# The last group of filling products in the first attention step, moved from in front of the score products to behind the masks

## Chip, cores and metric

The kernel runs on one core of a Trainium2 chip. The metric is the device time of one execution in microseconds; less is better.

## The reference

One decoder layer on `x` (4 x 256 tokens of 128 features): cross attention with 16 heads of 8 features over a context of 4 x 512 rows, then a mixture of experts with a shared one.

```python
# attention: q = layernorm(x), k = v = ctx, 16 heads of 8
energy = einsum('nqhd,nkhd->nhqk', q, k)
energy = where(mask == 0, -1e20, energy)
attn = softmax(energy / sqrt(8), axis=3)
x = x + einsum('nhqk,nkhd->nqhd', attn, v).reshape(N, Lq, 128) @ W_out.T + b_out
# experts: 8 of 256 inner features, the best two per token, and a shared one
xt = layernorm(x)
x = x + sum_e mlp_e(xt) * combine[:, e] + mlp_shared(xt)
```

## The kernel before

The attention runs in 16 steps `n` (4 batches times 4 groups of 4 heads). Each step has 4 key tiles `u` of 128 keys. Queries and keys are split into bf16 parts that are stacked on partitions, so that one bf16 product of 51 rows gives a score in nearly full precision.

For each softmax row a maximum is needed first. It is computed on scores with the queries on partitions: `max_scores` on TensorE (L1116, four products of 512 columns for a tile, two for each half `c`), then `row_max` on VectorE (L819, one pass for each half, and a short read-out of the accumulator). This runs `LOOK = 7` tiles ahead of the scores that are used. GpSimd splits the maxima of a step into parts (`shift_parts`, L655 to L661), TensorE transposes them with the queries (`misc_op("shift")`, L1069), and ScalarE copies them back (`shift_rows`, L425), so that the score product already subtracts the maximum. Then, for each key tile, TensorE makes the scores with the keys on partitions (`scores`, L1153), adds the mask by products with an identity (`masked`, L1167), and ScalarE takes the exponential (L488). The products with the values (`values`, L1182) of step `n-1` stand behind the masks of key tiles 0 and 1 of step `n`.

Every engine's program is written out by hand, and its order is the order of the calls; engines wait for each other by semaphores. On TensorE the loop of a key tile is: waits for the shift rows and for a free bank (`scores_free`), fillers, the look-ahead products and the scores in turn, the masks, then other small work. The products for the maxima alternate between two banks, so half `c` of a tile waits until `row_max` has taken the same half of the tile before.

`fill(count)` (L1219 to L1223) makes products of an identity with itself, 256 columns wide, into a bank that nobody reads before the value products overwrite it. It waits for nothing and nothing waits for it. In step 0 there are no value products yet, and three fillers stand in front of the products of each key tile (L1261, L1262).

VectorE, beside the maxima, turns the integer masks of the next batch into bf16 (`masks`, L794) in step 1 behind the maxima of tile 11. GpSimd, behind the split of step 1's maxima, places values for three groups (`place_v`, L672, six copies) and then splits the maxima of step 2.

Of the kernel before, what the change touches and what calls it, by code (L numbers as in the profile page):

```python
# [110 lines left out]
def build(nc, x, ctxT, ctx, mask, maskT, wo, bo, gateT, gbias, ffn, cst, idb, outT, comb):  # L111
    with ExitStack() as st:
# [147 lines left out]
        def misc_ops(n, u, place):  # L260
            b, g = divmod(n, GROUPS)
            at = (g, u, place)
            ops = []
            if (u, place) == (1 if n else 2, "b") and n + 1 < STEPS:
                ops.append(("shift", n + 1))
            if b + 1 < B:
                ops += {(1, 3, "b"): [("turn", 2 * b + 2)], (3, 3, "a"): [("turn", 2 * b + 3)]}.get(at, [])
            if b:
                ops += {(1, 0, "a"): [("oT", b - 1)], (1, 1, "a"): [("wout", b - 1)], (2, 0, "b"): [("xT", b - 1)],
                        (2, 3, "a"): [("gate", b - 1)]}.get(at, [])  # L270
            if (n, u, place) == CWT0:
                ops.append(("cwT", 0))
            return ops
# [7 lines left out]
        TURN_AT = 3  # L281
# [13 lines left out]
        def _(sp):  # L295
# [90 lines left out]
            for i, (h, r, _) in enumerate(OUTPUTS[:-1]):  # L386
                c = slice(HALF * h, HALF * (h + 1))
                sp.wait_ge(ot_ok, i + 1)
                sp.dma_start(outT[r, c], xn2[r, c]).then_inc(out_done, 16)
# [644 lines left out]
        def _(pe):  # L1034
# [61 lines left out]
            def max_scores(n, w, groups=range(CG)):  # L1096
                b, g = divmod(n, GROUPS)
                i, t = divmod(w, QT)
                tile = KT * n + w
                if w == 0 and groups[0] == 0:  # L1100
                    if b == 0:
                        pe.wait_ge(k0_ok, g + 1)
                        if g < 2:
                            pe.wait_ge((k0_half, q0_half)[g], 1)
                    elif g == 0:
                        pe.wait_ge(k_stacked[b], 16 * CG * SLOTS)
                    if g % 2 == 0:
                        pe.wait_ge(q_ok, 2 * b + g // 2 + 1)
                for c in groups:
                    r = CG * tile + c  # L1110
                    ring = CG * (2 if tile < LOOK else 1)
                    if r >= ring:
                        pe.wait_ge(max_taken, r - ring + 1)
                    for part in range(CG):
                        half = RG * part
                        ins = T.matmul(ps[half:half + RG, max_bank(n, w, c), :],  # L1116
                                       rows(q_st, b, c)[:, 2 * g + i, P * t + half:P * t + half + RG],
                                       rows(k_st, b, c)[:, 2 * g + i, :], start=True, stop=True, skip_group_check=True)
                    ins.then_inc(max_scored, 1)
# [18 lines left out]
            def scores_free(n, u):  # L1138
                if u == 0:
                    pe.wait_ge(shift_ok, n + 1)  # L1140
                if (n, u) == (0, 0):
                    pe.wait_ge(k0_ok, GROUPS)
                if (n, u) == (0, 1):
                    pe.wait_ge(max_taken, CG * (LOOK - 1))
                if KT * n + u >= 2:
                    pe.wait_ge(exp_ok, KT * n + u - 1)

            def scores(n, u, c):
                b, g = divmod(n, GROUPS)
                for i in range(2):  # L1150
                    for part in range(CG):
                        half = RG * part
                        T.matmul(ps[half:half + RG, 2 * (u % 2) + c, SQ * i:SQ * (i + 1)],  # L1153
                                 rows(k_st, b, c)[:, 2 * g + i, P * u + half:P * u + half + RG],
                                 rows(q_st, b, c)[:, 2 * g + i, :],
                                 start=(i == 0), stop=False, skip_group_check=True)

            def masked(n, u):
                b, g = divmod(n, GROUPS)
                if g == 0 and u == 0:  # L1160
                    pe.wait_ge(mt_ok, b + 1)
                    pe.wait_ge(ms_in, 32 * (b + 1))
                for c in range(CG):
                    for part in range(CG):
                        half = RG * part
                        turned = (mask_t if part == c else mask_s)[b % 2][RG * c:RG * (c + 1), u, :]
                        ins = T.matmul(ps[half:half + RG, 2 * (u % 2) + c, :].rearrange("p (i q) -> p i q", i=2),  # L1167
                                       identb[RG * c:RG * (c + 1), 0, RG * c:RG * (c + 1)],
                                       turned.unsqueeze(1).broadcast_to([RG, 2, SQ]),
                                       start=False, stop=True, skip_group_check=True)  # L1170
                ins.then_inc(scored, 1)

            def values(n, tiles):

                pe.wait_ge(exp_ok, KT * n + tiles[-1] + 1)
                if tiles[0] == 0:
                    pe.wait_ge(v_placed, CG * (n + 1))
                    if n:
                        pe.wait_ge(on_ok, n)
                for u in tiles:  # L1180
                    for j in range(GH):
                        ins = T.matmul(ps[32 * j:32 * j + 32, PVB, 0:SQ], v_st[:, n % GROUPS, u, j, :],  # L1182
                                       prob[n % 2][:, u, j, :], start=(u == 0), stop=(u == KT - 1),
                                       skip_group_check=True)
                if tiles[-1] == KT - 1:
                    ins.then_inc(pv_ok, 1)

            def transpose_out(n):
                pe.wait_ge(pv_copied, n + 1)
                for t in range(QT):  # L1190
                    ins = T.transpose(ps[:, PVB, SQ + P * t:SQ + P * (t + 1)], pv_sb[:, P * t:P * (t + 1)], ident)
                ins.then_inc(pvt_ok, 1)
# [12 lines left out]
            def h1(v, tiles=range(MT)):  # L1205
                e, h = UNITS[v]
                pe.wait_ge(wl_ok, e + 1)
                pe.wait_ge(xl_ok, 2 * (h + 1))
                if v == 1:
                    pe.wait_ge(exp_ok, KT * STEPS - 1)  # L1210
                if v > 1:
                    pe.wait_ge(sil_ok, v)
                x = [xn2_p[r][:, HALF * h:HALF * (h + 1)] for r in range(2)]
                for m in tiles:
                    ins = three(H1(v) + m, w_part(v, P * m), x)
                    if m == MT - 1 or v == LAST:
                        ins.then_inc(h1_ok, 1)

            def fill(count):  # L1219

                for _ in range(count):
                    T.matmul(ps[:, PVB, 0:2 * P], identb[:, 0, :], identb[:].rearrange("p a b -> p (a b)"),  # L1222
                             start=True, stop=True)  # L1223
# [25 lines left out]
            for n in range(STEPS):  # L1249
                for u in range(KT):  # L1250
                    if (n, u) == (STEPS - 1, 0):
                        pe.wait_ge(max_taken, QT * GH * STEPS)
                        h1(0)
                    if u == TURN_AT and n:
                        transpose_out(n - 1)
                    scores_free(n, u)
                    if (n, u) == (0, 0):
                        for c in range(CG):
                            scores(n, u, c)
                        masked(n, u)  # L1260
                    if n == 0:  # L1261
                        fill(3)  # L1262
                    for c in range(CG):
                        if KT * n + u + LOOK < TILES:
                            max_scores(*divmod(KT * n + u + LOOK, KT), [c])
                        if (n, u) != (0, 0):
                            scores(n, u, 1 - c)
                    if (n, u) != (0, 0):
                        masked(n, u)
                    for op in misc_ops(n, u, "a"):  # L1270
                        misc_op(*op)
                    if u in VALUES_AT and n:
                        values(n - 1, VALUES_AT[u])
                    for op in misc_ops(n, u, "b"):
                        misc_op(*op)
# [102 lines left out]
```

## Time and profile before

| | us |
|---|---|
| median of 3 runs | 217.92 |
| lowest, highest | 217.78, 218.1 |
| the profiled execution | 217.62 |
| its span on the core | 215.8 |

| engine | busy us | share of the span |
|---|---|---|
| TensorE, products (PE) | 200.4 | 93% |
| TensorE, weight loads (PEld) | 126.3 | 59% |
| VectorE (DVE) | 164.1 | 76% |
| ScalarE (ACT) | 144.9 | 67% |
| GpSimd (POOL) | 131.7 | 61% |

The weight loads run beside the products. Starts in the timeline are those of the profiler; products overlap in the array, so the duration of one is longer than the distance to the next. The share of an engine is an average over the span; what a place costs is read from the waits there. The attention steps run until about 130 us, the experts until the end. The edited place is at 24 us.

### The profile page before, as it was taken

The page shows a single profiled execution, that of the slowest core. Times are in us where ns is not written, and L with a number is a line of the kernel's source. Part 1 is how long each engine was busy: PE and PEld are TensorE (multiplying, and loading weights), DVE is VectorE, ACT ScalarE, POOL GpSimd, SP SyncE. Part 2 cuts the span into 40 slices and gives each one's busy share as a digit, 9 for nine tenths or more (in the row PEclk, how much of TensorE's full clock was granted, in tenths as well). Part 3 has the DMA queues.
Part 4 walks back from the last instruction along what each step waited for, and adds up shares of the span by engine and source line. Part 5 has one row for each costly group of instructions (what it writes and reads, how often), then busy time and mean ns, then how long its engine had stood idle before and what let it go on. Part 6 is the DMA issues. An engine that isn't in the chain of part 4 may idle for free.

```text
span 215.8 us, 5605 instructions
## 1 busy us (share of the span) xinstructions
PE 200.4 (93%) x2166; PEld 126.3 (59%) x2166; DVE 164.1 (76%) x420; ACT 144.9 (67%) x181; POOL 131.7 (61%) x219
## 2 busy tenths in 40 slices
PE   1899899999999999999999999999989999999992
PEld 0564345454554544554544454788868888888871
DVE  4999988988798888987879901578986648667673
ACT  4772678888788797778886869469445445656541
POOL 6067996789797967936415800587804656567740
PEclk9999999999999999999999999999999999999998
DMA  6745993654008320040000003321004411422003
GB/s 195 224 99 95 284 332 127 173 98 173 3 28 235 93 90 3 0 125 6 0 3 3 0 6 103 121 49 49 2 6 147 166 53 28 142 83 66 0 0 97
DMA packets 14858, 18.91 MB, mean 88 GB/s; under 512 B 1456, under 2 KB 9456, under 8 KB 14832
## 3 DMA queue, kind: packets, MB, share of 16 engines
q1 hardware_dynamic: 14224, 18.17, 28.9%
q10 hardware_dynamic: 608, 0.39, 0.7%
q8 instruction: 17, 0.28, 0.6%
q14 instruction: 9, 0.07, 0.1%
HBM read 14.59 MB, written 0.56 MB: 70 GB/s over the span
## 4 chain that ended last, share of the span: by engine, by line
PE 68%; DVE 21%; issue 4%; ACT 3%; DMA 2%; POOL 0%; DVEq 0%; ACTq 0%
PE ps L1197 28%; PE ps L1182 15%; DVE junk L819 13%; PE ps L1116 8%; PE ps L1167 4%; PE ps L1153 4%; PE ps L1069 2%; DMA vN<-in_ctx 2%; PE ps L1061 2%; DVE g_p L983 1%; PE ps L1079 1%; DVE prob L978 1%; DVE k_st L983 1%; PE ps L1089 1%; PE ps L1073 1%
## 5 line engine op out<-in xcount | busy, mean ns | idle before, releaser
L819 DVE CUSTOM_DVE_ANT_0 junk<-ps,mask_b 128x512 bf16<-128x512 f32 x128 | 82.5, 687 | 12.2 <-PE ps L1116 11.8
L488 ACT ACTIVATE prob<-ps 128x1024 f32<-128x1024 f32 x64 | 65.5, 1026 | 21.8 <-PE ps L1167 21.7
L751 POOL TENSOR_TENSOR prob<-prob 128x512 f32<-128x512 f32 x32 | 44.6, 1412 | 38.2 <-ACT prob L506 28.5
L1116 PE MATMUL ps<-k_st,q_st 51*64 51x512 bf16 x256 | 42.9, 391 | 5.5 <-DVE rmax L819 0.8
L1197 PE MATMUL ps<-xn_p,w_p 128*128 128x512 f32 x168 | 42.8, 398 | 0.0
L1153 PE MATMUL ps<-q_st,k_st 51*64 51x256 bf16 x512 | 41.9, 278 | 0.0
L1197 PEld LDWEIGHTS ps<-xn_p,w_p 128*128 128x128 f32 x168 | 30.8, 188 | 6.9 <-issue 0.4
L1182 PE MATMUL ps<-prob,v_st 128*32 128x256 f32 x512 | 34.1, 385 | 0.2 <-ACT prob L488 0.2
L1116 PEld LDWEIGHTS ps<-k_st,q_st 51*64 51x64 bf16 x256 | 13.8, 104 | 25.7 <-issue 11.5
L506 ACT ACTIVATE prob<-ps 128x1024 f32<-128x1024 f32 x17 | 17.5, 1029 | 16.6 <-PE ps L1197 14.7
L1167 PE MATMUL ps<-mask_t,identb 64*64 64x512 bf16 x128 | 24.7, 377 | 0.0
L1167 PE MATMUL ps<-mask_s,identb 64*64 64x512 bf16 x128 | 24.7, 378 | 0.0
L1182 PEld LDWEIGHTS ps<-prob,v_st 128*32 128x32 f32 x512 | 13.5, 109 | 14.6 <-ACT prob L488 5.9
L655 POOL CAST q_wide<-rmax 128x8 bf16<-128x8 f32 x16 | 6.1, 380 | 20.3 <-DVE rmax L819 20.3
L1153 PEld LDWEIGHTS ps<-q_st,k_st 51*64 51x64 bf16 x512 | 16.3, 105 | 1.7 <-issue 1.3
L978 DVE TENSOR_TENSOR ps<-prob,ps 128x1024 f32<-128x1024 f32 x11 | 13.5, 1227 | 2.9 <-POOL prob L751 2.5
L1222 PE MATMUL ps<-identb 128*128 128x256 bf16 x48 | 8.8, 322 | 4.7 <-DMA identb<-in_idb 4.7
L1167 PEld LDWEIGHTS ps<-mask_s,identb 64*64 64x64 bf16 x128 | 12.6, 106 | 0.0
L1167 PEld LDWEIGHTS ps<-mask_t,identb 64*64 64x64 bf16 x128 | 12.4, 106 | 0.0
L1197 PE MATMUL ps<-xn_p,k_st 128*128 128x512 f32 x48 | 12.1, 395 | 0.0
L1197 PE MATMUL ps<-k_st,w_p 128*128 128x512 f32 x42 | 11.1, 400 | 0.8 <-DVE k_st L983 0.8
L983 DVE TENSOR_TENSOR k_st<-ps,k_st 128x1024 fp32r<-128x1024 f32 x5 | 6.1, 1224 | 7.0 <-ACT k_st L513 7.0
(139 smaller groups left out, 334.5 us busy)
## 6 DMA issues: line engine op xcount, KB each, us to landing
prob<-comb_dram SPq DMA_DIRECT2D x16, 256.0 KB, 3.2
w_raw<-in_ffn SPq DMA_DIRECT2D x9, 384.0 KB, 3.5
k_st<-k_part SPq DMA_DIRECT2D x36, 64.0 KB
mask_i<-in_mask SPq DMA_DIRECT2D x4, 512.0 KB, 5.0
mask_ti<-in_maskT SPq DMA_DIRECT2D x4, 512.0 KB, 5.6
mask_s<-mask_t SPq DMA_DIRECT2D x8, 128.0 KB, 2.9
vN<-in_ctx SPq DMA_DIRECT2D x1, 768.0 KB, 8.7
kT<-in_ctxT SPq DMA_DIRECT2D x1, 512.0 KB, 8.8
```

Source lines behind the costliest of these rows:

```text
L488: nc.scalar.activation(prob[n % 2][:, u].rearrange("p j q -> p (j q)"), ps[:, bank:bank + 2, :].rearrange("p a q -> p (a q)"), ACT.Exp, sc ...
L506: nc.scalar.activation(sil[v % 2], ps[:, H1(v):H1(v) + MT, :].rearrange("p m t -> p (m t)"), ACT.Silu).then_inc(sil_ok, 1)
L751: G.tensor_tensor(own, own, cb[k % 3], ALU.mult).then_inc(scaled_ok, 1)
L819: V.tensor_tensor_reduce(out=junk[:, c, :], in0=ps[:, max_bank(n, w, c), :], in1=mask_b[:, QT * b + t, :], scale=1.0, scalar=LOWEST, op0=A ...
L978: V.tensor_tensor(product(v), sil[v % 2], ps[:, bank:bank + MT, :].rearrange("p m t -> p (m t)"), ALU.mult).then_inc(gat_ok, 1)
L983: V.tensor_tensor(g_p[v % 2][1].rearrange("p m t -> p (m t)"), product(v), g_p[v % 2][0].bitcast(F32).rearrange("p m t -> p (m t)"), ALU.s ...
L1116: ins = T.matmul(ps[half:half + RG, max_bank(n, w, c), :], rows(q_st, b, c)[:, 2 * g + i, P * t + half:P * t + half + RG], rows(k_st, b, c ...
L1153: T.matmul(ps[half:half + RG, 2 * (u % 2) + c, SQ * i:SQ * (i + 1)], rows(k_st, b, c)[:, 2 * g + i, P * u + half:P * u + half + RG], rows( ...
L1167: ins = T.matmul(ps[half:half + RG, 2 * (u % 2) + c, :].rearrange("p (i q) -> p i q", i=2), identb[RG * c:RG * (c + 1), 0, RG * c:RG * (c ...
L1182: ins = T.matmul(ps[32 * j:32 * j + 32, PVB, 0:SQ], v_st[:, n % GROUPS, u, j, :], prob[n % 2][:, u, j, :], start=(u == 0), stop=(u == KT - 1),
L1197: ins = T.matmul(ps[:, bank, :], lhs[a], rhs[b], start=start and k == 0, stop=stop and k == 2, skip_group_check=True)
L1222: T.matmul(ps[:, PVB, 0:2 * P], identb[:, 0, :], identb[:].rearrange("p a b -> p (a b)"), start=True, stop=True)
```

## The change

The three fillers of step 0's key tile 3 (`TURN_AT` is 3) are no longer issued in front of that tile's look-ahead products and scores; they are issued behind its masks. Their number and form stay. Those of key tiles 0, 1 and 2 stay where they are.

```diff
                         masked(n, u)
-                    if n == 0:
+                    if n == 0 and u < TURN_AT:
                         fill(3)
                     for c in range(CG):
                         if KT * n + u + LOOK < TILES:
 ...
                     if (n, u) != (0, 0):
                         masked(n, u)
+                    if (n, u) == (0, TURN_AT):
+                        fill(3)
                     for op in misc_ops(n, u, "a"):
                         misc_op(*op)
```

## Rows read from the trace of the kernel before

**Rows 1.** The page: span, busy time by engine, TensorE's granted clock in 40 slices

```profile
span 215.8 us, 5605 instructions
PE 200.4 (93%) x2166; PEld 126.3 (59%) x2166; DVE 164.1 (76%) x420; ACT 144.9 (67%) x181; POOL 131.7 (61%) x219
...
PEclk9999999999999999999999999999999999999998
```

**Rows 2.** The page: chain that ended last, share of the span by engine

```profile
PE 68%; DVE 21%; issue 4%; ACT 3%; DMA 2%; POOL 0%; DVEq 0%; ACTq 0%
```

**Rows 3.** The chain in order of time, 23.5 to 30.2 us: start, duration, what

```profile
24.05 0.33 PE ps L1069 x4
24.38 0.33 PE ps L1222 x3
...
25.09 0.69 DVE junk L819
```

**Rows 4.** Timeline of TensorE: start, duration, engine, line, operation, count, [idle before, releaser]

```profile
24.22 0.49 PE L1222 MATMUL ps<-identb 128*128 128x256 bf16 x3
24.64 0.40 PE L1116 MATMUL ps<-k_st,q_st 51*64 51x512 bf16 x2
...
24.89 0.38 PE L1116 MATMUL ps<-k_st,q_st 51*64 51x512 bf16 x2
...
25.10 0.38 PE L1167 MATMUL ps<-mask_t,identb 64*64 64x512 bf16 x1
...
25.93 0.40 PE L1116 MATMUL ps<-k_st,q_st 51*64 51x512 bf16 x2 [0.44 <-DVE rmax L819]
...
26.45 0.40 PE L1116 MATMUL ps<-k_st,q_st 51*64 51x512 bf16 x2
...
26.69 0.38 PE L1167 MATMUL ps<-mask_s,identb 64*64 64x512 bf16 x1
...
27.01 1.07 PE L1182 MATMUL ps<-prob,v_st 128*32 128x256 f32 x16
...
29.79 0.40 PE L1069 MATMUL ps<-identb,q_wide 128*128 128x128 bf16 x4
30.12 0.40 PE L1116 MATMUL ps<-k_st,q_st 51*64 51x512 bf16 x2
```

**Rows 5.** Timeline of VectorE: r19's, r20's and r21's read-outs, r22, the mask pass

```profile
24.51 0.08 DVE L819 DVE_READ_ACCUMULATOR2_ANT rmax<- 128x1 f32 x1
...
25.70 0.08 DVE L819 DVE_READ_ACCUMULATOR2_ANT rmax<- 128x1 f32 x1
...
26.31 0.08 DVE L819 DVE_READ_ACCUMULATOR2_ANT rmax<- 128x1 f32 x1
26.37 0.69 DVE L819 CUSTOM_DVE_ANT_0 junk<-ps,mask_b 128x512 bf16<-128x512 f32 x1
...
27.60 0.78 DVE L794 TENSOR_SCALAR mask_b<-mask_i 128x1024 bf16<-128x1024 int32 x1
```

**Rows 6.** Timeline of ScalarE: an exponential and the copy of step 1's shift rows

```profile
24.11 1.02 ACT L488 ACTIVATE prob<-ps 128x1024 f32<-128x1024 f32 x1 [0.85 <-PE ps L1167]
25.03 0.58 ACT L425 COPY q_st<-ps 128x512 bf16<-128x512 bf16 x1
```

**Rows 7.** GpSimd's timeline, and L655's durations (ns min/median/max)

```profile
26.71 1.11 POOL L672 COPY v_st<-vN 128x64 f32<-128x64 f32 x6
27.77 0.68 POOL L655 CAST q_wide<-rmax 128x8 bf16<-128x8 f32 x1
...
29.11 0.23 POOL L661 TENSOR_TENSOR q_wide<-s_rest,q_wide 128x8 bf16<-128x8 f32 x1
...
L655 POOL CAST q_wide<-rmax x16: 218/220/687, 16.4 to 120.2; 128x8 bf16<-128x8 f32 x16
```

**Rows 8.** SyncE's queue: mask load for batch 1; landing times of two mask loads

```profile
20.27 0.45 SPq L300 DMA_DIRECT2D mask_i<-in_mask  x1
...
DMA to landing us min/median/max: 5.4/5.8/6.1
```

**Rows 9.** Timeline of TensorE, 4 to 10 us: the fillers at the start

```profile
4.69 3.59 PE L1222 MATMUL ps<-identb 128*128 128x256 bf16 x16 [4.69 <-DMA identb<-in_idb]
```

## The prediction

> **What bounds the kernel now.** I read the busy line and the clock line of the page first [rows 1]: TensorE is busy for 93% of the span, and its granted clock shows a 9 in all slices but the last. Then the chain that ended last, by engine [rows 2]: 68% TensorE, 21% VectorE. So in most of the kernel a microsecond of TensorE work is a microsecond of time, but there are places where TensorE waits for the row maxima on VectorE. The question is which of the two holds at the edited place. The chain in order of time answers it for the stretch from 24 us on [rows 3]: four transposes (L1069), the three filling products (L1222), two score products for a maximum (L1116), and only then a maximum on VectorE (25.09). The three fillers of key tile 3 are therefore themselves on the path: VectorE waited for what stands behind them. After that maximum the path runs through VectorE until 26.4 us, and TensorE has idle time ahead of its products at 25.93 [rows 4].
>
> I count the maxima as r20, r21 and so on (two per tile; tile 10, which is step 0's key tile 3, has r20 and r21; tile 11 has r22 and r23). Each maximum has two products; c0 and c1 are the two halves of a tile.
>
> **Part 1, the fillers leave the front.** They cost 0.33 us on the path (24.38 to 24.71, three of 0.11) [rows 3]; from start to start it is 0.42 (24.22 to 24.64) [rows 4], which is the upper bound. Could something else hold c0 of tile 10 at 24.64? It waits for r18. r19's read-out ends at 24.51 + 0.08 = 24.59 [rows 5] and maxima follow each other at 0.61, so r18 is done by 23.98. Nothing else is due, so c0 starts at 24.64 - 0.33 = 24.31 and r20 at 25.09 - 0.33 = 24.76, where VectorE is already free (24.59). c1 of tile 10 could start 0.25 after c0 (24.64 to 24.89), at 24.56, but it waits for r19: a released product starts 0.06 to 0.15 after the read-out ends (26.31 + 0.08 to 26.45, and 25.70 + 0.08 to 25.93) [rows 4, 5], so 24.65. The masks start 0.21 later (24.89 to 25.10), at 24.86, and TensorE is free 0.32 after their start (26.69 to 27.01), at 25.18.
>
> **Part 2, the fillers stand behind the masks.** They take TensorE to 25.18 + 0.33 = 25.51. Their cover is the idle time ahead of tile 11: before, TensorE was free at 25.10 + 0.32 = 25.42 and started at 25.93. What is late next is one of two releases, both of which stand ahead of those products. r20 is read out at 24.76 + 0.69 = 25.45, which by 0.15 gives 25.60. The other is ScalarE's copy of the shift rows (L425), which the first scores of step 1 need and which stands in TensorE's queue before tile 11: it ends at 25.03 + 0.58 = 25.61 [rows 6], and is not earlier in the new order, because ScalarE had an exponential to finish first. With 0.06 to 0.15 behind it the products start at 25.67 to 25.76; I take 25.70. So the fillers (25.51) are covered with 0.19 to spare, and c0 of tile 11 gains 0.23 only. c1 of tile 11 doesn't care: it needs r21, which follows r20 by 0.61 and is read out at 24.76 + 0.61 + 0.69 = 26.06, so c1 starts at 26.12 instead of 26.45. Masks and the value products move with c1: 27.01 becomes 26.68. The loop gains 0.33. Without the cover the fillers would give 0.33 back and the sum would be nothing.
>
> **Part 3, what takes some of it back.** TensorE reaches the transposes of the next shift (L1069, 29.79) at 29.46. They need GpSimd's last piece (L661), which ends at 29.11 + 0.23 = 29.34 [rows 7]: before there was 0.45 between the two, afterwards 0.12. That is at the edge of the release time of 0.06 to 0.15, so between nothing and 0.03 is lost even if GpSimd runs as before. But it may not. In rows 7 the cast L655 takes 0.68 at 27.77, while the median of its 16 is 0.22, and it ends at 28.45, 0.07 after VectorE's mask pass (L794, 27.60 + 0.78) [rows 5]: GpSimd stood still for that pass. After the change r22 starts 0.23 earlier (26.14) and the mask pass at 27.37. Its input was issued at 20.27 and lands 5.4 to 6.1 later, by 26.4 [rows 8], so it isn't held. GpSimd's six copies (L672) start 0.175 apart from 26.71: the fifth at 27.42, the sixth at 27.59. Before, the pass came just behind the last; now it may come before the last two. Then they wait until 27.37 + 0.69 = 28.06, the fifth ends at 28.13, the sixth and the cast 0.18 later each, at 28.49: 0.04 later than before. L661 ends at 29.38, the transposes start at 29.44 to 29.53. Bounds: if no copy is shut out, the gain stays 0.33; if each piece behind the pass must run alone at its full length (0.24, 0.24, 0.22 after 28.06), the cast ends at 28.76, L661 at 29.65 and the transposes start at 29.80, which is no gain at all. I take 29.51, a gain of 0.28, because the copies in these rows overlap (six in 1.11) and the cast ended 0.07 after the pass, which is nearer to the first bound.
>
> The Trainium skill, SBUF — State Buffer, section Who interferes with whom, says that a tensor_scalar of VectorE in a 2-port mode and a GpSimd instruction exclude each other, and that whichever started first keeps the shared ports for its whole length. The cast of 0.68 beside the mask pass agrees with it. By that rule the two late copies are shut out if the pass starts in the gap before the fifth; were there no such exclusion, part 3 would cost at most 0.03 and the gain would be 0.30 to 0.33.
>
> **Behind 30 us** I expect nothing to be given back or added: VectorE waits for TensorE there (r26 behind the products at 30.12), and the chain stays with TensorE and the maxima [rows 2], so that a shift of the loop goes through to the end. No DMA and no wait is moved; the fillers touch a bank that the value products write only afterwards, on the same engine. The fillers of tiles 0 to 2 stay.
>
> **The sum.** -0.33 (fillers off the path) + 0 (their new place, covered) + 0.05 (GpSimd's release) = -0.28. The profiled execution took 217.62, of which 215.8 is the span; it becomes 217.34. The median of the three runs is 217.92, 0.30 above the profiled one, and I forecast against the median: 217.64, or 0.13% less.
>
> **The rivals.** (a) The gain is lost at GpSimd: the whole-length bound of part 3. For it: 0.12 us of slack is all that is left, and the 0.68 cast. Against it: the copies overlap. Time 217.82 to 217.92. A change that doesn't do what it says ends here too: if r20 doesn't start earlier because something that I don't see holds c0 of tile 10 until 24.64. (b) More than the sum: the start-to-start cost of the fillers is the true one, 0.42, and the later steps fall somewhat better. For it: 0.42 in rows 4. Against it: c1 of tile 10 is held by r19 and c0 of tile 11 by the copy on ScalarE, so only VectorE's path could use it. Time 217.4 to 217.5. (c) Slower, through TensorE's clock: fillers are what keeps TensorE busy beside these short products, and if without three of them in front of tile 10 the granted clock fell to its lower level, the products that follow would take about twice as long. The price: the 16 fillers at the kernel's start took 3.59 us, 0.22 each [rows 9], where those at 24.4 take 0.11; so a stretch of 3.6 us at that pace costs 1.8 us, and the time would be 219.7. It decides as soon as the clock falls at all; even 0.9 us at the lower level would cost 0.45 and use up more than the gain. Against it: the clock line shows full clock through the 0.5 us of idle at 25.4 (it shows a 9 in the slice of the slow fillers too, so the pace of the products is the better witness: the products from 24.64 and those behind the idle time come at full pace), and the change makes the total idle between 24 and 27 us smaller by a third of a microsecond, not larger.
>
> **How the numbers follow.** About 0.2%, or 0.44 us, is what a measurement of this kernel can tell from no change. Chances: the forecast (gain 0.2 to 0.35) 0.62, (a) 0.16, (b) 0.14, (c) 0.08. The forecast and (a) lie within 0.44. (b) is at the bound, and the three runs before spread over 0.32 us, so I count most of (b) and some of the forecast as faster: 0.18. Slower is (c) and a little for run-to-run spread on (a): 0.09. Same: 0.73. The range takes in the gain from nothing to 0.5 and half the spread of the runs on either side: 217.25 to 218.05.
>
> **What would show it.** Part 1: the products at 24.64 start near 24.31, and r20 near 24.76. Part 2: the fillers run from about 25.2 to 25.5, and the weight load or product of tile 11 waits at 25.7 for ScalarE's copy or for r20; value products at 26.68. Part 3: the mask pass at 27.4, GpSimd's copies stretched, the transposes at 29.5. If the transposes stand at 29.8 it is rival (a), if the pace of products doubles anywhere it is (c). The forecast is wrong if TensorE's time at 30 us and at the end of the span are not shifted by the same amount.

## The result and the profile after

| | before | after |
|---|---|---|
| median of 22 runs, us | 217.92 | 217.43 |
| lowest | 217.59 | 217.2 |
| ratio | | 0.9978, 95% interval 0.9968 to 0.9989 |
| the profiled execution / its span | 217.62 / 215.8 | 217.2 / 215.4 |

The kernel became 0.49 us faster in the medians; the interval of the ratio stands for 0.24 to 0.70 us. The forecast was 0.28 us less, with a range of 217.25 to 218.05. The measured median is in the range, at the far side of the forecast, and 0.22% is just beyond the bound of 0.2%, to which I had given 18 chances in 100. In some executions of most kernels, the one before included, the mean granted clock is about 0.99 of 2.4 GHz (0.996 or more in the others) and the time about 1 us longer, so a median also moves with how many of them it holds.

The chain in order of time, of the kernel after, from the second half of tile 9 on (start, duration, what). It answers to [rows 3]: the three fillers (L1222) are gone from it, and the products (L1116) follow the transposes (L1069).

```profile
23.36 0.30 PE ps L1116
...
23.99 0.33 PE ps L1069 x4
24.32 0.35 PE ps L1116 x2
...
24.69 0.69 DVE junk L819
...
25.39 0.60 DVE junk L819
...
26.06 0.30 PE ps L1116
```

The timeline of TensorE, kernel after, which answers to [rows 4]:

```profile
24.25 0.40 PE L1116 MATMUL ps<-k_st,q_st 51*64 51x512 bf16 x2
...
24.58 0.40 PE L1116 MATMUL ps<-k_st,q_st 51*64 51x512 bf16 x2
...
25.14 0.50 PE L1222 MATMUL ps<-identb 128*128 128x256 bf16 x3
25.60 0.40 PE L1116 MATMUL ps<-k_st,q_st 51*64 51x512 bf16 x2
...
26.06 0.40 PE L1116 MATMUL ps<-k_st,q_st 51*64 51x512 bf16 x2
...
26.62 1.07 PE L1182 MATMUL ps<-prob,v_st 128*32 128x256 f32 x16
...
29.44 0.38 PE L1069 MATMUL ps<-identb,q_wide 128*128 128x128 bf16 x4
```

Two traces can't be laid on each other as they are: the one after is already 0.06 us early before the edit. The second half of tile 9 starts at 23.36, where TensorE's timeline of the kernel before has it at 23.42:

```profile
23.42 0.40 PE L1116 MATMUL ps<-k_st,q_st 51*64 51x512 bf16 x2 [0.20 <-DVE rmax L819]
```

So I count all times from that product. From there to the next shift's transposes the kernel before takes 29.79 - 23.42 = 6.37 us, the kernel after 29.44 - 23.36 = 6.08. That is the gain of the edit in the trace, 0.29 us. The same count in every kernel below is the sharpest measure here, since what differs ahead of the edited place doesn't enter: in these traces the first fillers start between 4.59 and 4.86 us, when their input lands, and eight transposes (L1061) at about 9.4 us take from 0.61 us (kernel after) to 1.01 us (`none_tile3`, below).

The waits of the weight load ahead of tile 11 (first row) and of its second half (second row), kernel after. What comes late next is what the prediction named: ScalarE's copy (L425), then r21.

```profile
25.60 0.11 PEld L1116 LDWEIGHTS ps<-k_st,q_st 51*64 51x64 bf16 x2 [0.24 <-ACT q_st L425]
...
26.06 0.11 PEld L1116 LDWEIGHTS ps<-k_st,q_st 51*64 51x64 bf16 x2 [0.32 <-DVE rmax L819]
```

GpSimd's timeline after, which answers to [rows 7], and under it VectorE's mask pass, which answers to [rows 5]:

```profile
26.65 1.59 POOL L672 COPY v_st<-vN 128x64 f32<-128x64 f32 x6
28.19 0.21 POOL L655 CAST q_wide<-rmax 128x8 bf16<-128x8 f32 x1
...
29.06 0.23 POOL L661 TENSOR_TENSOR q_wide<-s_rest,q_wide 128x8 bf16<-128x8 f32 x1
```

```profile
27.27 0.69 DVE L794 TENSOR_SCALAR mask_b<-mask_i 128x1024 bf16<-128x1024 int32 x1
```

Before, the cast waited for the mask pass (0.68 instead of 0.22) and the six copies took 1.11. Now the pass comes before the last copies: all six take 1.59, one of the last two alone 0.70 instead of 0.23, and the cast 0.21.

Behind 30 us the shift stays: between the two traces it is 0.36 at 30.9 and 0.37 at 133.7 (both transposes of attention outputs), and 0.41 at the last pieces of output (210.84 and 212.09 before). So 0.04 us came in the experts' stretch. From those transposes to the last piece of output it is 78.39 us before and 78.35 after, and between 78.32 and 78.53 in the traces of the kernels below, so I don't put it down to the edit.

### The profile page after: what moved, and what is told of

Its sections match the earlier page's. It is cut to its first block, busy times and chain, and to the rows that moved or that the text cites. A ratio compares the mean times of both kernels' runs of the same rounds, so it can differ in the third digit from the quotient of the medians.

```text
span 215.4 us, 5606 instructions
## 1 busy us (share of the span) xinstructions
PE 200.5 (93%) x2166; PEld 126.2 (59%) x2166; DVE 164.0 (76%) x420; ACT 144.9 (67%) x181; POOL 131.6 (61%) x219
## 4 chain that ended last, share of the span: by engine, by line
PE 68%; DVE 21%; issue 4%; ACT 3%; DMA 2%; POOL 0%; DVEq 0%; ACTq 0%
PE ps L1197 28%; PE ps L1182 15%; DVE junk L819 13%; PE ps L1116 8%; PE ps L1167 4%; PE ps L1153 4%; PE ps L1069 2%; DMA vN<-in_ctx 2%; PE ps L1061 2%; DVE g_p L983 1%; PE ps L1079 1%; DVE prob L978 1%; DVE k_st L983 1%; PE ps L1089 1%; PE ps L1073 1%
## 5 line engine op out<-in xcount | busy, mean ns | idle before, releaser
L1116 PE MATMUL ps<-k_st,q_st 51*64 51x512 bf16 x256 | 43.0, 392 | 5.0 <-ACT q_st L418 0.8
L1116 PEld LDWEIGHTS ps<-k_st,q_st 51*64 51x64 bf16 x256 | 13.8, 104 | 25.1 <-issue 11.5
L655 POOL CAST q_wide<-rmax 128x8 bf16<-128x8 f32 x16 | 5.6, 352 | 19.9 <-DVE rmax L819 19.9
L1222 PE MATMUL ps<-identb 128*128 128x256 bf16 x48 | 8.8, 323 | 4.6 <-DMA identb<-in_idb 4.6
```

Source lines behind the costliest of these rows:

```text
L1116: ins = T.matmul(ps[half:half + RG, max_bank(n, w, c), :], rows(q_st, b, c)[:, 2 * g + i, P * t + half:P * t + half + RG], rows(k_st, b, c ...
```

## Experiments

All are against the same kernel before, in the same rounds. Theory T is that of the prediction: three fillers leave the path, are hidden in TensorE's idle time at the new place, and GpSimd gives a little back.

### The same change again, no filler, and more fillers

`moved` is the changed kernel as it is. The others:

```diff
 # none_tile3: the changed kernel without the group
-                    if (n, u) == (0, TURN_AT):
-                        fill(3)
 # behind_9: the changed kernel
                     if (n, u) == (0, TURN_AT):
-                        fill(3)
+                        fill(9)
 # front_9: the kernel before
                     if n == 0:
-                        fill(3)
+                        fill(9 if u == TURN_AT else 3)
```

> The changed kernel once more, timed beside the kernels below. Theory T (three fillers, 0.33 us, leave the path and are hidden in TensorE's idle time; GpSimd takes 0.04 back) expects 0.3 us less than before (ratio 0.9986), value products of step 1 at 26.7 and the transposes (L1069) at 29.5. Rival S (something more than the fillers' own time is gained) expects 0.45 us or more less (0.9979) and a shift between the traces that grows beyond 0.33 us somewhere behind 30 us.

> The three fillers of key tile 3 are left out altogether. Theory T: behind the masks they cost nothing, so the time equals that of the changed kernel, with tile 11's first products still at about 25.6, because ScalarE's copy of the shift rows holds them. Rival C (fillers keep TensorE's clock up, and their presence matters for the time): slower than the changed kernel by over 0.5 us, the pace of products falls somewhere. Rival H (the fillers behind the masks do cost, since before tile 11 only 0.04 us is left): faster than the changed kernel by 0.1 us or more.

> Nine fillers instead of three behind the masks of key tile 3. Theory T, from the rows: three fillers and the switch to the products take 0.42 us, so nine take 1.06; the masks end at 25.14 (trace of the changed kernel), tile 11's first products start at 26.20 and its second half 0.25 later at 26.45 instead of 26.06. So six more fillers (0.64 us of work) cost only 0.39 us against the changed kernel: 0.1 us slower than before. If nothing of them is hidden: 0.64 us more than the changed kernel.

> The order of the kernel before, with nine fillers instead of three in front of key tile 3's products. Theory T: they are wholly on the path, each 0.107 us, so 0.64 us more than before (ratio 1.0029), with r20 at 25.73 instead of 25.09. A theory by which TensorE's place in front is partly covered expects less, 0.3 us or below.

| kernel | median us (before 217.81) | ratio, 95% interval | second half of tile 9 to transposes, us |
|---|---|---|---|
| before | | | 29.79 - 23.42 = 6.37 |
| after | | 0.9978 (0.9968 to 0.9989) | 29.44 - 23.36 = 6.08 |
| moved | 217.60 | 0.9983 (0.9968 to 0.9998) | 29.48 - 23.36 = 6.12 |
| none_tile3 | 217.55 | 0.9990 (0.9973 to 1.0007) | 30.02 - 23.91 = 6.11 |
| behind_9 | 218.07 | 1.0007 (0.9991 to 1.0023) | 30.04 - 23.61 = 6.43 |
| front_9 | 218.58 | 1.0034 (1.0017 to 1.0051) | 30.56 - 23.54 = 7.02 |

`front_9` is the cleanest; two rows of its TensorE timeline:

```profile
24.33 1.15 PE L1222 MATMUL ps<-identb 128*128 128x256 bf16 x9
...
30.56 0.40 PE L1069 MATMUL ps<-identb,q_wide 128*128 128x128 bf16 x4
```

Six more fillers in front cost 7.02 - 6.37 = 0.65 us in the trace, where 0.64 was expected, and 0.77 in the medians. In front they are wholly on the path. In `none_tile3` tile 11 starts at the same distance as with the fillers (26.16 - 23.91 = 2.25, against 25.60 - 23.36 = 2.24), held by the same copy; its row of TensorE's timeline:

```profile
26.16 0.40 PE L1116 MATMUL ps<-k_st,q_st 51*64 51x512 bf16 x2 [0.39 <-ACT q_st L425]
```

So behind the masks three fillers cost nothing. That excludes rival H. In this trace the products keep their 0.40, so the clock (rival C of that run) has no part in the comparison of the traces. Whether the missing fillers make executions with a lower clock more frequent is not shown: 4 of the 12 of `none_tile3` have a mean granted clock of 0.990 or 0.991 and take 218.3 us or more, against 1 of 12 of `moved` and 6 of 35 of the kernel before beside them. With nine the cover is used up. `behind_9`, TensorE's timeline:

```profile
25.39 1.16 PE L1222 MATMUL ps<-identb 128*128 128x256 bf16 x9
26.48 0.40 PE L1116 MATMUL ps<-k_st,q_st 51*64 51x512 bf16 x2
...
26.73 0.38 PE L1116 MATMUL ps<-k_st,q_st 51*64 51x512 bf16 x2
```

The first half of tile 11 now waits for nothing but the fillers, and the second half comes 26.73 - 23.61 = 3.12 behind tile 9, against 2.70 in the kernel after: 0.42 more, where 0.39 was expected. Up to the transposes only 6.43 - 6.08 = 0.35 of it is left (0.31 against `moved`): with the later maxima the mask pass falls behind GpSimd's copies again, and GpSimd is no limit there.

`moved` says how far the medians can be trusted: the same kernel gained 0.49 us in one comparison and 0.21 in the other. The traces give 0.25 and 0.29, and both intervals hold 0.28. Rival S, by which more than the fillers' own time is gained, wanted a shift that grows; in the trace of `moved` it is 0.33 at 34.8 us and 0.35 to 0.37 at the last pieces of output, 0.06 of it from before the edit.

### GpSimd and the mask pass

```diff
 # mask_later: the changed kernel
-        MASKS_AT = [(1, 0), (3, 0), (7, 0)]
+        MASKS_AT = [(1, 1), (3, 0), (7, 0)]
 # shift_between: the changed kernel
                             max_scores(*divmod(KT * n + u + LOOK, KT), [c])
+                        if (n, u, c) == (0, TURN_AT, 0):
+                            misc_op("shift", 1)
 ...
                     for op in misc_ops(n, u, "b"):
-                        misc_op(*op)
+                        if op != ("shift", 1):
+                            misc_op(*op)
 # both: the two edits together
```

> The changed kernel with VectorE's mask pass for batch 1 moved from behind tile 11's maxima to behind tile 12's. Theory T (the pass shuts out GpSimd's copies and so holds the shift transposes at 29.5): the six copies take 1.11 us again instead of 1.59, the cast L655 0.22, and L661 ends near 28.9. The transposes are then set by TensorE alone, 6.04 us behind the second half of tile 9 (6.08 and 6.12 in the two traces of the changed kernel), so 0.04 to 0.08 us are gained. Rival N (the pass has nothing to do with GpSimd's times): copies stay at 1.59, no gain.

> The changed kernel with the transposes of step 1's shift rows moved behind the first half of tile 10's products. Theory T: r20 starts right behind r19, 0.17 us earlier, and r21 too, so tile 11's second half gains some 0.15; but tile 11's first half is still held by ScalarE's copy and the mask pass starts as before, so L661 ends as before and the next shift's transposes stay at 6.1 us behind the second half of tile 9: nothing gained. Rival G (GpSimd isn't a limit): 0.15 us gained, transposes at 5.95.

> Both edits of the two kernels before on the changed kernel. Theory T: with GpSimd out of the way the 0.15 us go through, so the transposes stand at 5.85 to 5.9 us behind the second half of tile 9, 0.2 us earlier than in the changed kernel and 0.5 us earlier than in the kernel before (ratio near 0.9977). Rival G: the sum of what each gave alone.

| kernel | median us (before 217.85) | ratio, 95% interval | tile 9 to transposes, us |
|---|---|---|---|
| mask_later | 217.46 | 0.9986 (0.9972 to 0.9999) | 29.43 - 23.39 = 6.04 |
| shift_between | 217.58 | 0.9991 (0.9979 to 1.0002) | 29.93 - 23.80 = 6.13 |
| both | 217.53 | 0.9984 (0.9972 to 0.9996) | 29.65 - 23.52 = 6.13 |

`mask_later` shows the loss to GpSimd by itself. Its GpSimd timeline:

```profile
26.68 1.12 POOL L672 COPY v_st<-vN 128x64 f32<-128x64 f32 x6
27.74 0.22 POOL L655 CAST q_wide<-rmax 128x8 bf16<-128x8 f32 x1
...
28.62 0.23 POOL L661 TENSOR_TENSOR q_wide<-s_rest,q_wide 128x8 bf16<-128x8 f32 x1
...
29.58 1.31 POOL L623 CAST q_wide<-q_rest 128x256 bf16<-128x256 f32 x2
```

With the pass out of the way the copies take 1.12, the cast 0.22, L661 ends at 28.85 and the transposes stand at 6.04, as written down beforehand. Where the pass went (29.44 to 30.13) two other casts of GpSimd (L623) take 1.31 instead of 0.91 in the kernel before, and TensorE's next products don't come later for it. So the pass stops GpSimd in both places, and it cost the changed kernel 0.04 us (0.08 against `moved`); a gain of that size can't be read from medians. This agrees with the Trainium skill, SBUF — State Buffer, section Who interferes with whom, which gives the ports to whichever of the two started first; here the pass started at 29.44 and the first of these casts at 29.58.

`shift_between` and `both` were to use this, and there Theory T missed. It expected no gain for the first, and none came, but not for its reason; for the second it expected 0.2 us. TensorE's timeline of `both`:

```profile
24.22 0.40 PE L1116 MATMUL ps<-k_st,q_st 51*64 51x512 bf16 x2
...
24.56 0.40 PE L1069 MATMUL ps<-identb,q_wide 128*128 128x128 bf16 x4
...
25.13 0.38 PE L1116 MATMUL ps<-k_st,q_st 51*64 51x512 bf16 x2
...
25.66 0.50 PE L1222 MATMUL ps<-identb 128*128 128x256 bf16 x3
26.09 0.40 PE L1116 MATMUL ps<-k_st,q_st 51*64 51x512 bf16 x2
```

r20 did come earlier (24.66 - 23.52 = 1.14 behind tile 9's second half, against 24.69 - 23.36 = 1.33). But the transposes now stand ahead of tile 10's second half, which starts at 1.61 instead of 1.22; r21, masks and fillers come later too, tile 11's first half comes at 2.57 instead of 2.24, and its second half at 2.82 instead of 2.70. In `shift_between` r20 is 0.18 earlier and r21 0.08 later by the same count, and the second half stands at 2.82 as well, where Theory T wanted it 0.15 earlier and saw GpSimd as the limit: its "nothing gained" was luck. I had followed only the maxima and left out the 0.33 us that the transposes themselves take on TensorE. Since GpSimd was free in `both` and the distance (6.13) is the same as in `shift_between`, the limit of both is TensorE's own order, not GpSimd. Rival G's sum (0.04 us gained by `mask_later` and 0.05 lost by `shift_between`, against 6.08) would be 6.09; it came nearer than Theory T's 5.85 to 5.9. Neither beats the changed kernel.

### What the other fillers do

```diff
 # no_fill_in_step0 / fill_tiles_0_1 / fill_tile_0, each without the group behind the masks
-                    if n == 0 and u < TURN_AT:
-                        fill(3)
 # fill_tiles_0_1
+                    if n == 0 and u < 2:
+                        fill(3)
 # fill_tile_0
+                    if n == 0 and u < 1:
+                        fill(3)
```

> The changed kernel without any filler in step 0 (twelve less). Theory T: those of key tiles 1 and 2 stand ahead of waits for a maximum and cost nothing, those of key tile 0 are worth at most 0.05 us, since r14 started 0.05 behind r13; so the time is that of the changed kernel or 0.05 less. Rival C (the clock needs them): the pace of products falls to 0.2 us for 256 columns somewhere behind 19 us and the time rises by 0.5 us or more.

> Fillers in front of key tiles 0 and 1 only (six instead of twelve). Without any, the granted clock was 0.50 from 23 to 29 us. Theory M (it is the idle time of TensorE between 19 and 22.7 us that let it fall, and the fillers of tiles 0 and 1 lie there): the clock stays at 1.00 and the time is that of the kernel without tile 3's fillers, 0.3 us below before (ratio 0.9986). Rival (each group of fillers is needed): the clock falls behind 23 us, and the time is 1 us or more above before.

> Fillers in front of key tile 0 only (three). Theory M leaves it open: a third of the idle time between 19 and 22.7 us is filled. If the clock holds, ratio 0.9986; if it falls, products of 0.64 us instead of 0.40 behind it and a ratio near 1.006. I expect that it holds less surely than with six: even odds.

| kernel | fillers at key tiles | median us (before 217.85, then 217.75) | ratio, 95% interval |
|---|---|---|---|
| no_fill_in_step0 | none | 219.39 | 1.0068 (1.0049 to 1.0086) |
| fill_tile_0 | 0 | 219.90 | 1.0090 (1.0058 to 1.0123) |
| fill_tiles_0_1 | 0, 1 | 218.40 | 1.0023 (0.9992 to 1.0055) |

Here Theory T was wrong and rival C right. Busy time by stretch for `no_fill_in_step0` (stretch, its length, then busy us of PE, PEld, DVE, ACT, POOL, then the granted clock, the DMA share and GB/s):

```profile
21.00:22.00 1.00, 0.82 (x16) 0.25 (x10) 0.97 (x7) 0.01 (x1) 0.54 (x3) 1.00 0.89 188
22.00:23.00 1.00, 0.34 (x6) 0.22 (x6) 1.00 (x3) 1.00 (x1) 0.84 (x4) 0.69 1.02 175
23.00:24.00 1.00, 1.00 (x16) 0.36 (x10) 0.79 (x5) 0.01 (x1) 0.89 (x2) 0.50 1.05 324
...
28.00:29.00 1.00, 1.00 (x12) 0.39 (x8) 0.83 (x3) 0.91 (x1) 0.62 (x2) 0.50 1.06 363
29.00:30.00 1.00, 1.00 (x24) 0.46 (x16) 0.00 (x0) 0.00 (x0) 0.85 (x4) 0.90 1.01 258
...
19.00:22.70 3.70, 2.15 (x31) 0.71 (x26) 3.67 (x15) 1.73 (x2) 2.67 (x11) 0.96 0.75 129
```

and two rows of its TensorE timeline:

```profile
22.66 0.64 PE L1116 MATMUL ps<-k_st,q_st 51*64 51x512 bf16 x2 [0.73 <-DVE rmax L819]
...
27.76 1.75 PE L1182 MATMUL ps<-prob,v_st 128*32 128x256 f32 x16
```

TensorE was busy for 2.15 of the 3.70 us from 19.0 on (3.45 in the kernel before), with its longest pause 0.73 us, up to the product at 22.66. Between 22 and 23 us the granted clock fell from 2.4 to 1.2 GHz (0.69 in that row, 0.50 in the next) and came back only behind 29 us, though the engine was busy nearly all that time: products of 0.64 instead of 0.40, 16 value products in 1.75 instead of 1.07. `fill_tile_0` shows the same between 23 and 30 us, behind 2.72 us of work in those 3.70. The Trainium skill, TensorE: Matmul & The Clock Gate, Part 1, says of the array that "the default state is throttled, and activity releases the throttle"; these rows agree in that the clock fell behind sparse work and came back under load, but the load lasted over 6 us before it did.

`fill_tiles_0_1` lies at the edge: its profiled execution (217.4) has the clock at 1.00 from 19 to 31 us, though TensorE had the same pause of 0.73 us there (it was busy for 3.09 of the 3.70 us), and the distance of the changed kernel (29.57 - 23.49 = 6.08). But its ten runs go from 217.29 to 219.82. Their mean granted clocks tell them apart: four of 217.29 to 217.75 us have 0.996 or more, three of 218.3 to 218.6 have 0.988 to 0.991, and the three of 219.5 or more have 0.984, as the runs of `no_fill_in_step0` have (0.983 or 0.984). So the clock fell in those as well; where in the kernel it fell is not shown, as no trace of one was taken. Theory M, by which six fillers keep the clock up, held in four runs of ten.

## Why the prediction was right, point by point

**Part 1 held.** r20 was to start 0.33 earlier, at 24.76; with the 0.06 us by which the trace after runs ahead it was at 24.75. Tile 10's second half was to be held by r19 until 24.65; it was at 24.64. The price per filler, 0.107 to 0.11 us, is confirmed by `front_9`.

**Part 2 held in what it gave, and the size of its cover was wrong.** On the clock of the kernel before, tile 11's first half came at 25.66 (25.70 forecast), its second half at 26.12 (26.12), the value products at 26.68 (26.68). The next late release was ScalarE's copy, as named. But "the fillers (25.51) are covered with 0.19 to spare" was too generous: I had taken 0.33 for three fillers, which is right for what they add between two other things, while their start to the earliest start of the products behind is 0.42 by [rows 4]. From 25.14 this makes 25.56, and the products started at 25.60: 0.04 to spare at the first half (0.01 if I take the 1.09 of `behind_9` less 0.64 for its six more), and 0.21 more at the second. The rows for it were there; I had put them down as an upper bound of part 1 only.

**Part 3 held.** The mask pass was to start at 27.37 and did at 27.33, the cast was to end at 28.49 and ended at 28.46, L661 at 29.38 and it was 29.35, the transposes at 29.51 and they were 29.50 (29.54 in `moved`). `mask_later` gives the part its cause: without the pass in that place 0.04 to 0.08 us come back.

**Behind 30 us** the shift is the same at 30.9 and at 133.7 to within 0.01 us, and 0.04 larger at the end.

**The rivals.** (a), all lost at GpSimd, is excluded by the traces: its whole-length bound wanted the transposes at 29.80, and they were at 29.50. (b), more than the sum: the first median, 217.43, lies in the range that I gave to it (217.4 to 217.5), but neither trace does (0.25 and 0.29), nor the second comparison (0.21). What makes the difference between 0.28 and 0.49 is not settled; it is within the interval, and 0.06 us of it was there in the trace before the edited place. That the first median came out near (b) is chance, as far as the traces show. (c), the clock: not for this change in its traces, and `none_tile3`, which lacks these three fillers altogether, keeps the clock in its trace too. But I held the mechanism for less likely than it is. It is real for the other fillers, and its price is near what I had worked out from the row of fillers at the start, 1.8 us there and 1.5 to 2.2 in the medians here. That is partly luck: I had reckoned with 3.6 us at the lower level and half of it lost, while the level lasted over 6 us and cost less than half of them. The reason that I gave against it, that the idle time between 24 and 27 us gets smaller, holds in the trace (TensorE busy for 2.45 us of the 3 before, 2.95 after), but no run shows that it is what kept the clock. The falls that were seen came behind sparse work from 19 us on, a stretch that this edit leaves alone.

## To carry to other kernels

Filling work belongs behind the last thing that another engine waits for, in the pause that follows, not in front of the products that feed it: the same three products cost 0.33 us in one place and nothing in the other. Before moving something forward by a third of a microsecond, follow every engine that now acts earlier, because passes that used to miss each other may meet; and count the moved work itself at its new place, which is what I forgot in `shift_between` and `both`. Where filling work is taken away rather than moved, look at the granted clock of each stretch and of every run, since one profile can show full clock where other runs lose it.

## What was not expected of the hardware

In the profiled execution the three fillers of the last tile can go without a trace, but with nine or twelve fewer TensorE's clock halved though no pause was longer than 0.73 us, and the low level lasted over 6 us under nearly full load. With six fewer the same pause did not halve it in the profiled execution, and the runs of one and the same kernel spread over 2.5 us, against 0.7 to 1.4 us in the others.
